# Set-up of a graph-attention layer: the output projection as three products on split operands, low parts made by GpSimd, another order

## The chip, the cores and the metric

The kernel runs on all 8 cores of one Trainium2 chip. Each core computes 1024 of the 8192 rows of the output; the cores don't exchange anything. The time is that of the slowest core in device microseconds. PE is TensorE, DVE is VectorE, ACT is ScalarE, POOL is GpSimd, SP is the queue that issues the DMAs.

## What is computed

```python
Wh = h @ W
e = Wh @ a_src + (Wh @ a_dst).T                      # leaky ReLU, masked by adj, softmax over 8192 columns
h_attn = softmax(e) @ Wh
h_enh = silu(ln(Wh @ fe1_w + fe1_b)) @ fe2_w + fe2_b
B, C, dt = split(Wh @ W_bcdt + b_bcdt)
ab = softmax(dt + A) * B @ abp_w + abp_b
hs = Wh * ab
h_part, z = split(hs @ W_hz + b_hz)
hs = (h_part * silu(z) + h_part * D) @ out_w + out_b  # the output projection
hs = hs * (1.0 + C @ cp_w + cp_b)
g = sigmoid(silu(ln(concat(h_attn, hs) @ g1_w + g1_b)) @ g2_w + g2_b)
x = ln(x + ln(g * h_attn + (1 - g) * hs + h_enh))
```

N is 8192, h has 256 columns, z and h_part have 512 each (four pieces of 128), all in float32.

## The kernel before

There are three stages, written by hand for each engine as a list of calls: `before` (the set-up), `attend` (the attention over 64 tiles of 128 source rows) and `after`. Each engine runs its list in order; semaphores join them. The change lies in `before`, with two waits in `attend`.

Products that must be exact to float32 are made of three passes in the faster format fp32r: an operand is split into a high part (a copy rounded to fp32r, made by ACT) and a low part (operand minus high part, made by DVE), and TensorE adds hi*hi, lo*hi and hi*lo (`product`, L131 to L133). The output projection (`out_part`, L408) is not split: it multiplies the raw float32 operands `out_w` and `sz`, and each such matmul shows as two MATMUL records.

The set-up works on two groups g of 512 of the core's own rows. In order: Wh; dt, B and the C row; the softmax over dt (`softmax`, `shares`, `a_turn`); `ab`, `abp`, `h0` (hs before W_hz, split by `h0_high` and `h0_low`); then for each of the four pieces m `hz(g, m)` on PE (z first, then h_part, 12 matmuls), `z_silu` and `add_D` on ACT, `u_product(g, m)` on DVE (into `sz`); then `out_part`. W_hz is split by `high_hz` (ACT) and `low_hz` (DVE, L554). Each hz piece takes two of the eight PSUM banks, so a fifth piece waits for the first one's `u_product`.

Meanwhile DVE computes `scores` for all 8192 rows: 64 tiles of 128x256, one SCALAR_TENSOR_TENSOR each (L570), with both inputs (`x_sb`, `wd`) in SBUF. These calls lie between the others in DVE's list; `scores(h)` is four tiles. When all 64 are made, their extremes go through TensorE twice (`turn_extremes`, `spread_extremes`), the factors `f`, `q` and `r` follow (L632 to L647), and then the first weights of the attention, `weight(0)` on DVE (L899) and `w_high(0)` on ACT (L831). Tile 0 on PE (L791) waits for these and, by PE's own order, for the end of `out_part(1, 4)`.

x arrives in 16 pieces through eight slots; SP refills a slot when its scores are made. GpSimd makes the identity matrix at the start and has nothing more to do until the last stage.

## Time and profile before

| what | value |
|---|---|
| median of 3 runs | 338.74 us (335.64 to 372.95) |
| the profiled execution | 337.97 us; span of its slowest core 335.8 us, clock 0.994 |
| spans of the 8 cores | 332.7 to 335.8 us |
| PE busy | 322.8 us (96%), 2281 instructions |
| DVE busy | 297.4 us (89%) |
| ACT busy | 227.1 us (68%) |
| POOL busy | 23.6 us (7%), 47 instructions |
| set-up | 0 to 69.9 us, tile 0 starts at 69.87 |
| attention | 69.9 to about 257 us |

The span counts from the first to the last instruction of the slowest core; the execution's own time is 2.2 us more. A row of a timeline gives start, duration, engine, line, operation and tiles, and in brackets the idle time before it and what ended it. Instructions on an engine overlap a little, so a row's duration is some 0.08 us more than its step to the next one.

### The profile page before, as it was taken

The page shows a single profiled execution, that of the slowest core. Times are in us where ns is not written, and L with a number is a line of the kernel's source. Part 1 is how long each engine was busy: PE and PEld are TensorE (multiplying, and loading weights), DVE is VectorE, ACT ScalarE, POOL GpSimd, SP SyncE. Part 2 cuts the span into 40 slices and gives each one's busy share as a digit, 9 for nine tenths or more (in the row PEclk, how much of TensorE's full clock was granted, in tenths as well). Part 3 has the DMA queues.
Part 4 walks back from the last instruction along what each step waited for, and adds up shares of the span by engine and source line. Part 5 has one row for each costly group of instructions (what it writes and reads, how often), then busy time and mean ns, then how long its engine had stood idle before and what let it go on. Part 6 is the DMA issues. An engine that isn't in the chain of part 4 may idle for free.

```text
span 335.8 us, 6391 instructions; the slowest of 8 cores (332.7 to 335.8 us)
## 1 busy us (share of the span) xinstructions
PE 322.8 (96%) x2281; PEld 295.2 (88%) x2281; DVE 297.4 (89%) x544; ACT 227.1 (68%) x415; POOL 23.6 (7%) x47
## 2 busy tenths in 40 slices
...
GB/s 171 305 315 290 190 264 302 332 289 277 318 304 296 305 339 312 325 325 315 294 346 305 332 296 307 181 265 243 2 6 0 0 2 0 2 34 2 0 33 62
DMA packets 21414, 69.55 MB, mean 207 GB/s; under 512 B 2178, under 2 KB 7042, under 8 KB 17284
## 3 DMA queue, kind: packets, MB, share of 16 engines
...
HBM read 68.05 MB, written 1.06 MB: 206 GB/s over the span
## 4 chain that ended last, share of the span: by engine, by line
PE 91%; ACT 3%; DVE 2%; DMA 1%; issue 1%; POOLq 0%; POOL 0%; SPq 0%; DVEq 0%; ACTq 0%
PE ps L795 18%; PE ps L791 18%; PE ps L792 18%; PE ps L408 4%; PE ps L1133 3%; PE ps L1135 3%; PE ps L1134 3%; PE ps L131 3%; PE ps L132 3%; PE ps L133 3%; PE ps L1145 2%; PE ps L1158 2%; PE ps L1156 2%; PE ps L1157 2%; DMA early_xt_raw<-xt_own 1%
## 5 line engine op out<-in xcount | busy, mean ns | idle before, releaser
L791 PE MATMUL ps<-ring_g_hi,ring_w_hi 128*128 128x258 f32 x504 | 122.9, 282 | 0.0
L792 PE MATMUL ps<-ring_g_lo,ring_w_hi 128*128 128x256 f32 x504 | 122.2, 281 | 0.0
L831 ACT ACTIVATE ring_w_hi<-ring_m 128x1024 fp32r<-128x1024 f32 x64 | 67.8, 1059 | 40.7 <-DVE ring_m L899 21.2
L791 PEld LDWEIGHTS ps<-ring_g_hi,ring_w_hi 128*128 128x128 f32 x504 | 94.9, 188 | 0.3 <-issue 0.2
L792 PEld LDWEIGHTS ps<-ring_g_lo,ring_w_hi 128*128 128x128 f32 x504 | 94.7, 188 | 0.2 <-issue 0.2
L899 DVE SCALAR_TENSOR_TENSOR ring_m<-he,q_all,ring_adj 128x1024 f32<-128x1024 f32 x64 | 81.8, 1278 | 0.0
L905 DVE SCALAR_TENSOR_TENSOR ring_w_lo<-ring_m,ring_w_hi 128x1024 fp32r<-128x1024 f32 x64 | 78.0, 1218 | 0.7 <-ACT ring_w_hi L831 0.7
L795 PE MATMUL ps<-ring_g_hi,ring_w_lo 128*128 128x258 f32 x504 | 70.8, 282 | 0.0
L795 PEld LDWEIGHTS ps<-ring_g_hi,ring_w_lo 128*128 128x128 f32 x504 | 64.6, 189 | 0.0
L818 ACT ACTIVATE ring_x_in<-ring_x_in,f_all 128x256 f32<-128x256 f32 x64 | 31.9, 501 | 0.0
L570 DVE SCALAR_TENSOR_TENSOR early_junk<-early_x_sb,early_wd 128x256 f32<-128x256 f32 x64 | 22.9, 422 | 0.0
L911 DVE TENSOR_TENSOR ring_g_lo<-ring_x_in,ring_g_hi 128x512 fp32r<-128x512 f32 x32 | 22.0, 686 | 0.9 <-ACT ring_g_hi L825 0.6
L1078 POOL TENSOR_SCALAR gate_rs<-gate_y_mv 128x2 f32<-128x2 f32 x8 | 2.2, 280 | 287.4 <-DVE gate_y_mv L1313 287.4
L1230 ACT ACTIVATE gate_v_raw<-ps,columns_sb 128x256 f32<-128x256 f32 x32 | 16.6, 561 | 8.2 <-PE ps L1145 8.2
L825 ACT CAST ring_g_hi<-ring_x_in 128x512 fp32r<-128x512 f32 x32 | 19.8, 619 | 0.0
L1223 ACT ACTIVATE gate_y<-gate_y,gate_off,gate_rs 128x512 f32<-128x512 f32 x16 | 12.7, 810 | 7.3 <-DVE gate_off L1317 7.3
L851 ACT ACTIVATE ring_xt_slot<-ring_xt_slot 128x1024 f32<-128x1024 f32 x16 | 16.8, 1049 | 0.0
L408 PE MATMUL ps<-long_sz,long_out_w 128*128 128x512 f32 x32 | 14.4, 598 | 0.1
L1305 DVE TENSOR_TENSOR gate_y<-ps,ring_bias 128x512 f32<-128x512 f32 x16 | 10.9, 679 | 3.3 <-PE ps L1135 3.1
L131 PE MATMUL ps<-long_h_hi,long_W_hz_hi 128*128 128x512 f32 x32 | 12.9, 403 | 0.0
L1322 DVE TENSOR_TENSOR gate_v_lo<-gate_v_raw,gate_v_hi 128x512 fp32r<-128x512 f32 x16 | 10.9, 680 | 2.1 <-ACT gate_v_hi L1234 2.0
L133 PE MATMUL ps<-long_h_lo,long_W_hz_hi 128*128 128x512 f32 x32 | 12.5, 390 | 0.0
...
## 6 DMA issues: line engine op xcount, KB each, us to landing
...
```

Of the source, the lines that this page charges most:

```text
L131: nc.tensor.matmul(out, w_hi[:, k, cols], a_hi(k), start=(k == 0), stop=False)
L133: last = nc.tensor.matmul(out, w_hi[:, k, cols], a_lo(k), start=False, stop=(k == K - 1))
L408: last = nc.tensor.matmul(outs[g][b], raw["out_w"][:, k, b * P:(b + 1) * P], sz[:, g, k], start=(k == 0), stop=(k == DK - 1))
L570: stt(out=junk[:, n % 2], in0=x_sb[:, c % X_SLOTS, h % 2 * HALF + k], scalar=1.0, in1=wd[:, :], op0=ALU.mult, op1=ALU.mult, accum_out=d_al ...
L791: nc.tensor.matmul(ps[:, s, 0:FE], w, g_hi[:, c % GC, k], start=begin, stop=False)
L792: nc.tensor.matmul(ps[:, s, 0:F], w, g_lo[:, c % GC, k], start=False, stop=False)
L795: last = nc.tensor.matmul(ps[:, s, 0:FE], w_lo[:, t % WS, s * P:(s + 1) * P], g_hi[:, c % GC, k], start=False, stop=False)
L818: nc.scalar.activation(g, g, ACT.Copy, scale=f_all[:, t, 0:1]).then_inc(sem["g"], 1)
L831: nc.scalar.activation(w_hi[:, t % WS], m[:, t % MS], ACT.Relu).then_inc(sem["w_hi"], 1)
L899: stt(out=m[:, t % MS], in0=r_bc, scalar=q_all[:, t:t + 1], in1=a, op0=ALU.max, op1=ALU.min).then_inc(sem["m"], 1)
L905: stt(out=w_lo[:, t % WS], in0=m[:, t % MS], scalar=0.0, in1=w_hi[:, t % WS].bitcast(F32), op0=ALU.max, op1=ALU.subtract).then_inc(sem["w_ ...
L911: nc.vector.tensor_tensor(g_lo[:, c % GC], x_in[:, c % XS], g_hi[:, c % GC, :, 0:F].bitcast(F32), ALU.subtract).then_inc(sem["g_lo"], 1)
```

## The change

The output projection is split like the other products: `high_out` (ACT) and `low_out` (POOL) split `out_w`, `u_high` (ACT) and `u_low` (POOL, over `sz` in place) split each of the eight 128x512 pieces of u; `out_part` makes three fp32r matmuls for each raw one. `low_hz` moves from DVE to POOL. A semaphore `pool_lows` counts POOL's eleven subtractions. ACT loads the table of Exp ahead (`exp_table`). The lists of PE, ACT and DVE are written in another order: `scores(a, b)` now takes any range of tiles, seven between two `u_product` instead of mostly eight, `u_product(1, 2)` and `u_product(1, 3)` stand in the chain of the extremes, `abp(1)` behind `hz(0, 0)`. Since `u_hi` lies where the attention has its buffers, the first `g_high` (ACT) and the first load of `xt_slices` (SP) wait for `out_mm`.

```diff
-HALVES = {"W": 1, "dt": 3, "b": 4, "W_hz": 5}
-
-
-JOBS = [("wh", 0), ("wh", 1), ("wd", 0), ("dt", 0), ("wc", 0), ("b", 0), ("dt_turn", 0), ("dt", 1), ("b", 1), ("dt_turn", 1), ("a_turn", 0), ("sc", 0),
-        ("abp", 0), ("a_turn", 1), ("sc", 1), ("abp", 1), ("hz0", 0), ("hz1", 0), ("hz2", 0), ("hz3", 0),
+HALVES = {"W": 1, "dt": 3, "b": 4, "W_hz": 5, "out_w": 7}
+POOL_LOWS = {"W_hz": 1, "out_w": 3, "u": 4}
...
+        def low_hz(k):
+            pool.wait_ge(sem["weight_hi"], HALVES["W_hz"] + k)
+            nc.gpsimd.tensor_tensor(lo["W_hz"][:, k], raw["W_hz"][:, k], hi["W_hz"][:, k].bitcast(F32), ALU.subtract).then_inc(sem["pool_lows"], 1)
+
+        def low_out():
+            pool.wait_ge(sem["weight_hi"], HALVES["out_w"])
+            nc.gpsimd.tensor_tensor(lo["out_w"][:, :, :], raw["out_w"], hi["out_w"][:, :, :].bitcast(F32), ALU.subtract).then_inc(sem["pool_lows"], 1)
+
+        def u_low(g, m):
+            pool.wait_ge(sem["u_hi"], g * DK + m + 1)
+            nc.gpsimd.tensor_tensor(u_lo[:, g, m], sz[:, g, m], u_hi[:, g, m].bitcast(F32), ALU.subtract).then_inc(sem["pool_lows"], 1)
+
+        low_hz(0), low_hz(1), low_out()
+        for g in range(GROUPS):
+            for m in range(DK):
+                u_low(g, m)
...
-                pe.wait_ge(sem["weight_lo"], HALVES["W_hz"] + k)
+                pe.wait_ge(sem["pool_lows"], POOL_LOWS["W_hz"] + k)
...
-            pe.wait_ge(sem["in_out_w"], 16)
             if out_made[g] == 0:
                 outs[g] = [bank(pe, "out", g, b, "hs", g * FK + b + 1) for b in range(FK)]
             for k in range(out_made[g], upto):
-                pe.wait_ge(sem["u"], g * DK + k + 1)
+                pe.wait_ge(sem["u_hi"], g * DK + k + 1)
+                pe.wait_ge(sem["pool_lows"], POOL_LOWS["out_w"])
                 for b in range(FK):
-                    last = nc.tensor.matmul(outs[g][b], raw["out_w"][:, k, b * P:(b + 1) * P], sz[:, g, k], start=(k == 0), stop=(k == DK - 1))
+                    cols = slice(b * P, (b + 1) * P)
+                    nc.tensor.matmul(outs[g][b], hi["out_w"][:, k, cols], u_hi[:, g, k], start=(k == 0), stop=False)
+                    nc.tensor.matmul(outs[g][b], lo["out_w"][:, k, cols], u_hi[:, g, k], start=False, stop=False)
+                pe.wait_ge(sem["pool_lows"], POOL_LOWS["u"] + g * DK + k)
+                for b in range(FK):
+                    last = nc.tensor.matmul(outs[g][b], hi["out_w"][:, k, b * P:(b + 1) * P], u_lo[:, g, k], start=False, stop=(k == DK - 1))
                 last.then_inc(sem["out_mm"], 1)
...
-        dt(0), constants(), b_part(0), dt_turn(0), dt(1), b_part(1), dt_turn(1), a_turn(0), sc_rows(0), abp(0), a_turn(1), sc_rows(1), abp(1)
-        hz(0, 0), hz(0, 1), hz(0, 2), hz(0, 3), hz(1, 0), hz(1, 1), hz(1, 2), hz(1, 3)
+        dt(0), constants(), dt_turn(0), dt(1), b_part(0), b_part(1), a_turn(0), dt_turn(1), abp(0), sc_rows(0), sc_rows(1), a_turn(1)
+        hz(0, 0), abp(1), hz(0, 1), hz(0, 2), hz(0, 3), hz(1, 0), hz(1, 1), hz(1, 2), hz(1, 3)
         out_part(0, 3), turn_extremes(), out_part(0, 4), spread_extremes(), out_part(1, 4)
...
+        def high_out():
+            act.wait_ge(sem["in_out_w"], 16)
+            nc.scalar.copy(hi["out_w"][:, :, :], raw["out_w"]).then_inc(sem["weight_hi"], 1)
+
+        def u_high(g, m):
+            act.wait_ge(sem["u"], g * DK + m + 1)
+            nc.scalar.copy(u_hi[:, g, m], sz[:, g, m]).then_inc(sem["u_hi"], 1)
+
+        def exp_table():
+
+            nc.scalar.activation(dt_b[:, :], dt_b[:, :], ACT.Exp, scale=0.0)
...
-        high_bcdt(2 * S), wh_high(1, 0), wh_copy(1, 0), wd_copy(), wh_high(1, 1), wh_copy(1, 1), high_bcdt(0), dt_copy(0), c_high(), softmax(0), dt_copy(1)
-        b_copy(0), high_hz(0), high_hz(1), softmax(1), b_copy(1), row_copy(0), h0_high(0, 0), h0_high(0, 1), row_copy(1), z_silu(0, 0)
-        h0_high(1, 0), add_D(0, 0), h0_high(1, 1), z_silu(0, 1), add_D(0, 1), z_silu(0, 2), add_D(0, 2), z_silu(0, 3), add_D(0, 3)
-        z_silu(1, 0), add_D(1, 0), z_silu(1, 1), add_D(1, 1), z_silu(1, 2), add_D(1, 2), z_silu(1, 3), add_D(1, 3)
+        high_bcdt(2 * S), wh_high(1, 0), wh_copy(1, 0), wd_copy(), wh_high(1, 1), wh_copy(1, 1), dt_copy(0), high_bcdt(0), c_high(), softmax(0), dt_copy(1)
+        b_copy(0), high_hz(0), b_copy(1), high_hz(1), softmax(1), h0_high(0, 0), h0_high(0, 1), row_copy(0), row_copy(1), z_silu(0, 0), add_D(0, 0)
+        h0_high(1, 0), h0_high(1, 1), z_silu(0, 1), add_D(0, 1), high_out(), u_high(0, 0), z_silu(0, 2), add_D(0, 2), u_high(0, 1), z_silu(0, 3), add_D(0, 3)
+        u_high(0, 2), z_silu(1, 0), add_D(1, 0), u_high(0, 3), z_silu(1, 1), add_D(1, 1), u_high(1, 0), z_silu(1, 2), add_D(1, 2), u_high(1, 1)
+        z_silu(1, 3), add_D(1, 3), exp_table(), u_high(1, 2), u_high(1, 3)
...
-        wh_low(1, 0), wh_low(1, 1), low_bcdt("b", 0), scores(0), maximum(0), scores(1), c_weights(), shares(0), maximum(1), low_hz(0), ab(0)
-        low_hz(1), shares(1), h0(0, 0), h0(0, 1), ab(1), h0_low(0, 0), h0_low(0, 1), h0(1, 0), scores(2), h0(1, 1), h0_low(1, 0), h0_low(1, 1)
-        scores(3), scores(4), scores(5), u_product(0, 0), scores(6), u_product(0, 1), scores(7), scores(8), u_product(0, 2), scores(9), scores(10)
-        u_product(0, 3), scores(11), scores(12), u_product(1, 0), scores(13), scores(14), u_product(1, 1), scores(15)
+        wh_low(1, 0), wh_low(1, 1), scores(0, 2), maximum(0), low_bcdt("b", 0), scores(2, 5), shares(0), c_weights(), scores(5, 8), ab(0), maximum(1)
+        scores(8, 9), h0(0, 0), h0(0, 1), shares(1), h0_low(0, 0), h0_low(0, 1), ab(1), scores(9, 14), h0(1, 0), scores(14, 15), h0(1, 1)
+        scores(15, 18), h0_low(1, 0), scores(18, 20), h0_low(1, 1), scores(20, 24), u_product(0, 0), scores(24, 31), u_product(0, 1), scores(31, 38)
+        u_product(0, 2), scores(38, 45), u_product(0, 3), scores(45, 52), u_product(1, 0), scores(52, 59), u_product(1, 1), scores(59, 64)
...
+        u_product(1, 2)
...
+                    if i == 0:
+                        sp.wait_ge(sem["out_mm"], GROUPS * DK)
...
+            if c == 0:
+                act.wait_ge(sem["out_mm"], DK)
```

What stands on VectorE around the `h0` of group 0, before (L554 with `long_W_hz_lo` is `low_hz`, L586 `ab`, L575 `maximum`, L581 `shares`, L591 `h0`):

```order
L575 TENSOR_REDUCE early_st<-ps 128x4
L554 TENSOR_TENSOR long_W_hz_lo<-long_W_hz_raw,long_W_hz_hi 128x1024
L586 TENSOR_TENSOR early_bb<-ps,early_bb 128x512
L554 TENSOR_TENSOR long_W_hz_lo<-long_W_hz_raw,long_W_hz_hi 128x1024
L579 RECIPROCAL early_st<-early_st 128x4
L581 TENSOR_TENSOR early_e<-early_e,early_st 128x512
L591 SCALAR_TENSOR_TENSOR long_wh<-ps,columns_sb,long_wh 128x512 x2
```

The same place of the change (L602 is `scores`, L618 `ab`, L607 `maximum`, L623 `h0`, L613 `shares`):

```order
L602 SCALAR_TENSOR_TENSOR early_junk,d_all<-early_x_sb,early_wd 128x256 x3
L618 TENSOR_TENSOR early_bb<-ps,early_bb 128x512
L607 TENSOR_REDUCE early_st<-ps 128x4
L602 SCALAR_TENSOR_TENSOR early_junk,d_all<-early_x_sb,early_wd 128x256
L623 SCALAR_TENSOR_TENSOR long_wh<-ps,columns_sb,long_wh 128x512 x2
L611 RECIPROCAL early_st<-early_st 128x4
L613 TENSOR_TENSOR early_e<-early_e,early_st 128x512
```

The two `low_hz` are gone, four scores stand around `ab` and `maximum`, and `h0` comes before the shares of group 1.

VectorE from the last `u_product` but three to the spread extremes, before (L570 `scores`, L599 `u_product`, L621 to L632 the extremes):

```order
L599 SCALAR_TENSOR_TENSOR long_sz<-ps,columns_sb,long_sz 128x512
L570 SCALAR_TENSOR_TENSOR early_junk,d_all<-early_x_sb,early_wd 128x256 x8
L599 SCALAR_TENSOR_TENSOR long_sz<-ps,columns_sb,long_sz 128x512
L570 SCALAR_TENSOR_TENSOR early_junk,d_all<-early_x_sb,early_wd 128x256 x4
L621 TENSOR_REDUCE loc<-d_all 128x1
L622 TENSOR_REDUCE loc<-d_all 128x1
L624 TENSOR_SCALAR loc<-loc 128x1
L626 TENSOR_REDUCE early_pair<-ps 2x1
L628 TENSOR_SCALAR early_both<-ident,early_pair 2x2
L599 SCALAR_TENSOR_TENSOR long_sz<-ps,columns_sb,long_sz 128x512
L632 COPY ext<-ps 128x2
```

and of the change (L602 `scores`, L631 `u_product`, L653 to L665 the extremes):

```order
L631 SCALAR_TENSOR_TENSOR long_sz<-ps,columns_sb,long_sz 128x512
L602 SCALAR_TENSOR_TENSOR early_junk,d_all<-early_x_sb,early_wd 128x256 x7
L631 SCALAR_TENSOR_TENSOR long_sz<-ps,columns_sb,long_sz 128x512
L602 SCALAR_TENSOR_TENSOR early_junk,d_all<-early_x_sb,early_wd 128x256 x5
L653 TENSOR_REDUCE loc<-d_all 128x1
L654 TENSOR_REDUCE loc<-d_all 128x1
L656 TENSOR_SCALAR loc<-loc 128x1
L631 SCALAR_TENSOR_TENSOR long_sz<-ps,columns_sb,long_sz 128x512
L659 TENSOR_REDUCE early_pair<-ps 2x1
L661 TENSOR_SCALAR early_both<-ident,early_pair 2x2
L631 SCALAR_TENSOR_TENSOR long_sz<-ps,columns_sb,long_sz 128x512
L665 COPY ext<-ps 128x2
```

Seven scores stand between two products, and the last two products stand inside the chain of the extremes, ahead of L659 and of L665. GpSimd's new work, between the identity and the attention:

```order
L295 AFFINE_SELECT ident<-ident 128x128
L300 TENSOR_TENSOR long_W_hz_lo<-long_W_hz_raw,long_W_hz_hi 128x1024 x2
L304 TENSOR_TENSOR long_out_w_lo<-long_out_w_raw,long_out_w_hi 128x1024
L308 TENSOR_TENSOR long_u_lo<-long_sz,early_u_hi 128x512 x8
L801 TENSOR_LOAD flag
```

Eleven subtractions, all with both inputs in SBUF, have come to an engine that had none there.

## Rows read from the trace of the kernel before

**Rows 1.** By stages: length; busy PE, PEld, DVE, ACT, POOL (instructions); clock, DMA share, GB/s.
```profile
33.40:55.80 22.40, 22.37 (x98) 17.98 (x96) 21.27 (x98) 12.85 (x19) 0.00 (x0) 1.00 0.84 246
...
73.30:257.00 183.70, 183.70 (x1534) 183.08 (x1534) 177.79 (x188) 136.45 (x245) 0.00 (x0) 1.00 0.81 264
```

**Rows 2.** Timeline of TensorE, from the first W_hz product to tile 0.
```profile
33.39 0.80 PE L131 MATMUL ps<-long_h_hi,long_W_hz_hi 128*128 128x512 f32 x1
...
55.83 5.39 PE L408 MATMUL ps<-long_sz,long_out_w 128*128 128x512 f32 x12
...
61.16 1.89 PE L408 MATMUL ps<-long_sz,long_out_w 128*128 128x512 f32 x4
...
63.30 7.13 PE L408 MATMUL ps<-long_sz,long_out_w 128*128 128x512 f32 x16
69.87 0.68 PE L791 MATMUL ps<-ring_g_hi,ring_w_hi 128*128 128x258 f32 x1
```

**Rows 3.** Timeline of VectorE and ScalarE, from the last scores to tile 0.
```profile
60.29 0.09 DVE L570 DVE_READ_ACCUMULATOR early_junk<-early_x_sb,early_wd 128x1 f32 x1
...
61.37 0.28 DVE L626 TENSOR_REDUCE early_pair<-ps 2x1 f32<-2x128 f32 x1 [0.42 <-PE ps L416]
...
67.05 1.27 DVE L899 SCALAR_TENSOR_TENSOR ring_m<-he,q_all,ring_adj 128x1024 f32<-128x1024 f32 x1
...
68.36 1.06 ACT L831 ACTIVATE ring_w_hi<-ring_m 128x1024 fp32r<-128x1024 f32 x1 [0.79 <-DVE ring_m L899]
```

**Rows 4.** Groups by line and form: output<-inputs, count, busy us, mean ns, idle before.
```profile
L478 ACT CAST long_h_hi<-long_wh 128x512 fp32r<-128x512 f32 x4 | 2.5, 615 | 1.1 <-DVE long_wh L591 1.1
...
L554 DVE TENSOR_TENSOR long_W_hz_lo<-long_W_hz_raw,long_W_hz_hi 128x1024 fp32r<-128x1024 f32 x2 | 2.4, 1219 | 0.1
```

**Rows 5.** Timeline of VectorE: idle times, then the pace of scores and u_product.
```profile
21.85 0.69 DVE L575 TENSOR_REDUCE early_st<-ps 128x4 f32<-128x512 f32 x1 [0.81 <-PE ps L375]
...
37.75 0.69 DVE L554 TENSOR_TENSOR long_h_lo<-long_wh,long_h_hi 128x512 fp32r<-128x512 f32 x1 [0.44 <-ACT long_h_hi L478]
...
42.51 0.75 DVE L599 SCALAR_TENSOR_TENSOR long_sz<-ps,columns_sb,long_sz 128x512 f32<-128x512 f32 x1
...
54.83 0.75 DVE L599 SCALAR_TENSOR_TENSOR long_sz<-ps,columns_sb,long_sz 128x512 f32<-128x512 f32 x1
...
58.25 0.75 DVE L599 SCALAR_TENSOR_TENSOR long_sz<-ps,columns_sb,long_sz 128x512 f32<-128x512 f32 x1
```

**Rows 6.** Timeline of GpSimd in the last stage.
```profile
273.44 0.74 POOL L1072 TENSOR_TENSOR late_x_own<-late_x_own,late_ln_b 128x256 f32<-128x256 f32 x1
...
281.15 1.25 POOL L1072 TENSOR_TENSOR late_x_own<-late_x_own,late_ln_b 128x256 f32<-128x256 f32 x1
...
294.25 0.22 POOL L1086 TENSOR_SCALAR gate_sd<-gate_mv 128x2 f32<-128x2 f32 x1 [1.89 <-DVE gate_mv L1349]
...
323.80 0.77 POOL L1086 TENSOR_SCALAR gate_sd<-gate_mv 128x2 f32<-128x2 f32 x1 [2.68 <-DVE gate_mv L1349]
```

**Rows 7.** Timeline of VectorE beside those GpSimd instructions.
```profile
273.50 0.69 DVE L1317 SCALAR_TENSOR_TENSOR gate_off<-gate_y_mv,gate_rs 128x2 f32<-128x2 f32 x1 [1.15 <-POOL gate_rs L1080]
...
278.47 0.16 DVE L1317 SCALAR_TENSOR_TENSOR gate_off<-gate_y_mv,gate_rs 128x2 f32<-128x2 f32 x1
...
281.13 0.68 DVE L1322 TENSOR_TENSOR gate_v_lo<-gate_v_raw,gate_v_hi 128x512 fp32r<-128x512 f32 x1
...
323.80 0.69 DVE L1322 TENSOR_TENSOR gate_v_lo<-gate_v_raw,gate_v_hi 128x512 fp32r<-128x512 f32 x1
324.41 0.42 DVE L1342 SCALAR_TENSOR_TENSOR gate_tg<-gate_tg,he 128x256 f32<-128x256 f32 x1
```

**Rows 8.** By stages, at the end (columns as in rows 1).
```profile
326.00:328.00 2.00, 1.14 (x11) 0.95 (x9) 2.00 (x9) 0.00 (x0) 0.00 (x0) 1.00 0.19 66
328.00:330.00 2.00, 0.00 (x0) 0.00 (x0) 1.90 (x10) 0.10 (x1) 1.57 (x4) 1.00 0.00 0
...
332.00:334.00 2.00, 0.00 (x0) 0.00 (x0) 0.82 (x4) 0.60 (x1) 0.81 (x2) 0.50 0.15 51
```

More of the change, by code:

```diff
@@ L214, in before @@
             arena = second if n in ("W_hz", "out_w") else first
-            if n == "out_w":
-                raw[n] = arena.place(n, [P, k, c])[:, :, :]
-                continue
             hi[n] = arena.place(n + "_hi", [P, k, c], F32R)
```

29 lines of the change are left out of this document (15 added, 14 removed).

## The prediction

> **What bounds the kernel now.** I read the view by stages first, then the timelines of the set-up, then the last stage's timeline for how GpSimd and VectorE get on. In the attention PE is busy all the time (183.70 of 183.70 us) and the W_hz stage is the same (22.37 of 22.40) [rows 1]. So the attention keeps its length, and the change is worth what it does to the start of tile 0, 69.87 us [rows 2]. Two chains meet there. PE's own: the W_hz products from 33.39 to 55.83, then the raw output projection, whose last 16 records run from 63.30 into tile 0 [rows 2]. The other is VectorE's: the last score ends at 60.4, the extremes go through PE, the first weights are begun at 67.05, and ACT has rounded them at 68.36 + 1.06 = 69.42 [rows 3]. The second chain is only 0.45 us ahead of the first. A gain on PE alone is therefore worth next to nothing; both chains must move, and a loss on either counts in full.
>
> **The change, part by part.** *Output projection.* 96 hz matmuls take 55.83 - 33.39 = 22.4 us, 0.23 each; 16 raw ones take (69.87 - 63.30) / 8 = 0.82 to 5.33 / 6 = 0.89 each [rows 2]. Three passes cost 0.69, so PE saves 16 x 0.13 to 0.20 = 2.1 to 3.2 us. PE also gets to hz earlier, as `abp(1)` moves behind `hz(0, 0)`.
>
> *ACT* gains one 128x1024 copy and eight of 128x512 at 0.62 [rows 4], some 6 us, in a stretch where it is busy 12.85 of 22.40 [rows 1]. That is covered; without the cover it would delay `z_silu` and so PE by as much. Each `u_high` waits for `u_product`, and ACT's later `z_silu` stand behind it: ACT now goes at VectorE's pace. The Exp table is loaded ahead; before it was too. The two waits in `attend` are for output products done before tile 0: nothing. Behind SP's wait stand the loads of chunk 5 on, with four chunks in hand: nothing.
>
> *VectorE without GpSimd.* It loses two `low_hz` of 1219 ns, 2.3 us [rows 4]. It stood idle four times between 21.85 and 37.75, 2.3 us together (the first 0.81, the last 0.44) [rows 5], and scores are put into such gaps; but up to `u_product(0, 0)` there are 24 scores as before, and the chain a_turn, ab, abp, h0 keeps its waits. I take 0.3 of it (bounds 0 and 2.3). `u_product(0, 0)` goes from 42.51 [rows 5] to 39.9. A product of 0.75 steps 0.66 (rows overlap by some 0.08), and from one at 54.83 to the next at 58.25, with eight scores, are 3.42, so a score steps 0.345 [rows 5].
>
> *GpSimd beside VectorE.* This is the term that decides. An undisturbed GpSimd subtraction or addition of 128x256 with both inputs in SBUF takes 0.74 us, a tiny instruction 0.22 [rows 6]. That makes (0.74 - 0.22) / 256 = 2.0 ns per column: 1.26 us for 128x512, 2.3 for 128x1024 (bounds 0.74 and, in proportion, 1.48 and 2.96). While the one at 273.44 ran, VectorE's 128x2 instruction at 273.50, also with two SBUF inputs, took 0.69 instead of 0.16 and ended as GpSimd did [rows 6, 7]. The other way round, VectorE's two-input subtraction at 281.13 made GpSimd's next take 1.25 instead of 0.74 [rows 6, 7]. So the two exclude each other; VectorE is held for GpSimd's time less 0.14, which is 1.12 us per `u_low` and 2.16 per 128x1024. Who wins in VectorE's unbroken run of scores? At 323.80 a GpSimd instruction met a two-input subtraction, took 0.77 instead of 0.22, and so got in at about 324.35, before VectorE's next two-input instruction at 324.41 [rows 6, 7]. GpSimd waits for one instruction, not for the run. Scores read `x_sb` and `wd`, both in SBUF: every `u_low` that meets scores stops them for 1.12 us. Instructions that read PSUM (ab, maximum, h0, u_product) I take as not held.
>
> The rule against this change is in the Trainium skill, "SBUF — State Buffer", section "Who interferes with whom": a VectorE instruction with two SBUF inputs contends with a GpSimd instruction that reads SBUF, and whoever starts second is blocked for the whole instruction. By that rule, the trace agrees (0.69 against 0.16). Its price for a GpSimd tensor_tensor stands in "GPSIMD Engine Reference", "Elementwise — side-by-side cycle accounting": about 2.6 cycles per element at 1.2 GHz, by which 128x512 would be an estimated 1.1 us plus dispatch, and the sum below would hardly change.
>
> *The sum.* Up to `u_product(0, 0)` three 128x1024 subtractions hold the port for 6.5 us. The two `low_hz` (4.3) fall beside ab, maximum and two h0 (0.6 + 0.6 + 1.3 = 2.5 of PSUM work) and into the idle time still left, of which I take 1.4: 0.4 is lost. `low_out` falls into scores: 2.2. Sum 2.6 (bounds 0 and 6.5): the product comes at 42.5. Then five steps of seven scores, a product and a held `u_low`, 7 x 0.345 + 0.66 + 1.12 = 4.20, against 3.1 without and 3.42 before: 21.0, `u_product(1, 1)` at 63.5. Then 0.66 + 5 x 0.345 + 1.12 = 3.5: scores end at 67.0, 6.6 late. From there to the rounded weights it was 69.42 - 60.4 = 9.0. Off it go 0.66 (`u_product(1, 3)` no longer stands before the weights) and 0.4 (two split products, 1.4, stand ahead of the spread in place of two raw ones, 1.8 [rows 2]); on it come 0.25 (`u_product(1, 2)`, 0.66, in a wait of 0.42 [rows 3]) and what the last two `u_low` hold: the 128x1 instructions L634 and L640 read SBUF twice, as the held one at 273.50 did; between 0 and 2.2, I take 1.5. Tail 9.7. Weights are ready at 76.7, tile 0 starts at 76.8, **6.9 us late**. PE's last product needs `u_low(1, 3)` by about 71.6; with 24 passes from 69.5 it ends at 75.0, so it isn't the bound. The profiled execution's own time was 337.97, so 344.9; I say **345**. The runs shown have a median of 338.74, 0.8 above that execution.
>
> **Rivals.** *A: GpSimd costs VectorE nothing.* For it: GpSimd was in nobody's way in the set-up, and the engines meet in only a few places of this trace. Against it: rows 7. Then 39.9 + 5 x 3.08 + 2.4 = 57.7, tail 9.0 - 0.8 = 8.2, weights at 65.9; PE, with its 2.1 to 3.2 us and the earlier hz, ends its products at 65.5 to 66.6. Tile 0 at 66.2, 3.7 early: 334.3, not slower. It decides wherever a `u_low` costs VectorE under about 0.3 us each.
>
> *B: VectorE's run of scores keeps GpSimd out* until a product that reads PSUM comes (0.66 of 1.12 hidden). Six `u_low` then cost 0.5 each, 3 us, the early three some 1.3, the tail 1.5 as before: 3.7 of gain turns into 2.5 late, 340.5. Against it: 323.80.
>
> *C: the forecast's waits bring more.* With VectorE at 4.20 per piece and PE needing 12 x 0.23 = 2.8, PE waits 1.4 per piece, and some 3 us before the output products, the extremes and tile 0. At the trace's end PE has its last work at 326.00 + 1.14; the granted clock was still 1.00 (2.4 GHz) up to 330.00, and 0.50 (1.2 GHz) from 332.00 on [rows 8]. One gap of over 4 us would put the following tile at half speed: about 3 us more, 348.
>
> **How the numbers follow.** The forecast gets 0.65, with its own range 342.5 to 347.5 (the tail's hold from 0 to 2.2, GpSimd's 1.26 from 1.0 to 1.48 with eleven of them, less or more cover for `low_hz`). A gets 0.15, B 0.10, C 0.10. The range 337 to 349 leaves out A and little else. A change of 2%, about what a measurement of this kernel can tell from none, is 6.8 us, so the likeliest case lies on the bound: half of it (0.33) and most of C make slower 0.43; the other half, A and B make within 2% 0.54; faster by over 2% would need 331, below every case: 0.03.
>
> **What the changed profile would show.** Right: GpSimd rows of about 1.26 and 2.3 us, more where they had to wait; `scores` with a median of 0.42 and about eight of them from 1.2 to 2.6 us; `u_product` every 4.2 us; last score at 67; idle PE before hz pieces and before tile 0, which starts at 76.8 with ACT's first rounded weights as the last wait; `out_part` passes 0.23 apart; the attention's stretch unchanged. Wrong: scores that all take 0.42 beside GpSimd (A), GpSimd rows of 3 us with unhurt scores (B), a granted clock under 1 between 60 and 80 (C), or a tile 0 that waits for `u_low`.

## The result, and the profile after

The changed kernel takes **343.88 us** (median), the kernel before in the same session 339.74. The ratio is 1.017, with a 95% interval of 1.013 to 1.021: slower, and the interval holds the 2% bound. In some executions of any kernel here the cores of a die are granted a lower clock and take some per cent longer; the medians count these in, but the ratios, and e2's 354.63 and e3's 340.4 in the table below, leave them out. The profiled execution took 343.53 us, beside 337.97 before: 5.6 us more.

First the stages of the changed kernel, on its slowest core, with the columns of [rows 1].

```profile
33.40:55.80 22.40, 19.96 (x84) 15.21 (x83) 22.12 (x75) 9.95 (x16) 6.86 (x4) 1.00 0.73 230
55.80:66.20 10.40, 7.02 (x23) 4.95 (x21) 10.40 (x38) 5.90 (x9) 4.32 (x3) 0.84 0.84 271
66.20:75.86 9.66, 7.80 (x33) 5.87 (x34) 9.07 (x23) 6.72 (x14) 2.54 (x2) 1.00 0.80 271
75.86:257.00 181.14, 181.13 (x1520) 181.06 (x1521) 176.19 (x175) 135.70 (x241) 0.00 (x0) 1.00 0.85 269
```

TensorE, busy 22.37 of 22.40 us in the W_hz stage before [rows 1], is now busy 19.96; VectorE is busy 22.12. The attention is untouched: from tile 0 to the end are 341.4 - 75.86 = 265.5 us, and were 335.8 - 69.87 = 265.9. So the whole loss lies ahead of tile 0. There is GpSimd, whose timeline was empty here before:

```profile
23.56 4.91 POOL L300 TENSOR_TENSOR long_W_hz_lo<-long_W_hz_raw,long_W_hz_hi 128x1024 fp32r<-128x1024 f32 x2 [22.06 <-ACT long_W_hz_hi L463]
38.45 2.51 POOL L304 TENSOR_TENSOR long_out_w_lo<-long_out_w_raw,long_out_w_hi 128x1024 fp32r<-128x1024 f32 x1 [9.98 <-ACT long_out_w_hi L467]
43.33 1.46 POOL L308 TENSOR_TENSOR long_u_lo<-long_sz,early_u_hi 128x512 fp32r<-128x512 f32 x1 [2.37 <-ACT early_u_hi L471]
...
68.24 2.54 POOL L308 TENSOR_TENSOR long_u_lo<-long_sz,early_u_hi 128x512 fp32r<-128x512 f32 x2 [2.62 <-ACT early_u_hi L471]
```

And VectorE beside it, in its timeline (the partners of [rows 3] and [rows 5]):

```profile
19.05 0.69 DVE L607 TENSOR_REDUCE early_st<-ps 128x4 f32<-128x512 f32 x1 [0.30 <-PE ps L393]
...
23.69 0.69 DVE L618 TENSOR_TENSOR early_bb<-ps,early_bb 128x512 f32<-128x512 f32 x1
...
24.89 1.30 DVE L602 SCALAR_TENSOR_TENSOR early_junk<-early_x_sb,early_wd 128x256 f32<-128x256 f32 x1
...
26.13 1.40 DVE L623 SCALAR_TENSOR_TENSOR long_wh<-ps,columns_sb,long_wh 128x512 f32<-128x512 f32 x2
...
38.62 2.61 DVE L602 SCALAR_TENSOR_TENSOR early_junk<-early_x_sb,early_wd 128x256 f32<-128x256 f32 x1
...
41.86 0.74 DVE L631 SCALAR_TENSOR_TENSOR long_sz<-ps,columns_sb,long_sz 128x512 f32<-128x512 f32 x1
...
43.21 0.41 DVE L602 SCALAR_TENSOR_TENSOR early_junk<-early_x_sb,early_wd 128x256 f32<-128x256 f32 x1
...
43.56 1.51 DVE L602 SCALAR_TENSOR_TENSOR early_junk<-early_x_sb,early_wd 128x256 f32<-128x256 f32 x1
...
46.04 0.74 DVE L631 SCALAR_TENSOR_TENSOR long_sz<-ps,columns_sb,long_sz 128x512 f32<-128x512 f32 x1
...
66.17 0.08 DVE L602 DVE_READ_ACCUMULATOR early_junk<-early_x_sb,early_wd 128x1 f32 x1
...
69.15 0.39 DVE L667 TENSOR_TENSOR rng<-ext 128x1 f32<-128x1 f32 x1
...
69.82 0.97 DVE L673 SCALAR_TENSOR_TENSOR rng<-ext,rng 128x1 f32<-128x1 f32 x1
...
73.14 1.28 DVE L935 SCALAR_TENSOR_TENSOR ring_m<-he,q_all,ring_adj 128x1024 f32<-128x1024 f32 x1
```

There are three things to see. First, a score takes 0.41 us, but the one at 43.56, begun 0.23 us after GpSimd's subtraction, takes 1.51 and ends at 45.07, 0.28 after it in the records. One score behind each of the first six `u_product` is held like this, and `low_out` and a `low_hz` hold one each (2.61 and 1.30). So the step from one `u_product` to the next is 46.04 - 41.86 = 4.18 us, where [rows 5] had 3.42 with one score more. Second, what has an input in PSUM is not held: beside the two `low_hz` (23.56 to 28.47) `ab` takes 0.69 and two `h0` 1.40, as before, and the last `u_product`, at 67.86, takes 0.73 although a `u_low` begins at 68.24. Third, two operations on one element, L667 and L673, take 0.39 and 0.97 instead of 0.16, because GpSimd makes its last two low parts just then.

ScalarE rounds the first weights from 74.45 on, its timeline says, and TensorE's shows where all this arrives:

```profile
74.45 1.06 ACT L867 ACTIVATE ring_w_hi<-ring_m 128x1024 fp32r<-128x1024 f32 x1 [0.29 <-DVE ring_m L935]
```

```profile
55.18 0.50 PE L132 MATMUL ps<-long_h_hi,long_W_hz_hi 128*128 128x512 f32 x1 [1.14 <-DVE long_sz L631]
59.38 0.47 PE L427 MATMUL ps<-early_u_hi,long_out_w_hi 128*128 128x512 f32 x1 [2.54 <-issue]
66.88 0.27 PE L439 MATMUL ps<-ident,loc 128*2 128x128 f32 x1 [1.52 <-DVE loc L656]
...
74.05 0.63 PE L431 MATMUL ps<-long_u_lo,long_out_w_hi 128*128 128x512 f32 x2
75.86 0.36 PE L825 MATMUL ps<-ring_g_hi,ring_w_hi 128*128 128x258 f32 x1 [1.19 <-ACT ring_w_hi L867]
```

TensorE has waits of 1.1 to 2.5 us now that it had not. The one of 2.54 us, for which the profile names no releaser, ends right behind VectorE's fifth `u_product` (58.54 + 0.74), and two others end behind work of VectorE. Tile 0 starts at 75.86 [69.87 in rows 2] behind ScalarE's rounded weights, though the last output product ended 1.2 us earlier. VectorE's groups by line say the same in one row:

```profile
L602 DVE SCALAR_TENSOR_TENSOR early_junk<-early_x_sb,early_wd 128x256 f32<-128x256 f32 x64 | 32.7, 565 | 0.0
```

Mean 565 ns over 64 scores, of which eight were held.

**A measure for small differences.** Cores start their first product 1 to 2 us apart, as their first loads land, and the slowest core is partly the latest. So I also give the *set-up*: from the first product on x to the first record of tile 0, the median of the eight cores in their timelines. Before 61.95 us, after 68.88: 6.9 more. Behind tile 0 every core of every kernel here takes 265.4 to 266.5.

### The profile page after: what moved, and what is told of

Read it like the earlier page. It is cut to its first block, busy times and chain, and to the rows that moved or that the text cites. A ratio compares the mean times of both kernels' runs of the same rounds, so it can differ in the third digit from the quotient of the medians.

```text
span 341.4 us, 6458 instructions; the slowest of 8 cores (339.7 to 341.4 us)
## 1 busy us (share of the span) xinstructions
PE 321.2 (94%) x2297; PEld 297.5 (87%) x2297; DVE 306.4 (90%) x542; ACT 232.9 (68%) x425; POOL 41.9 (12%) x58
## 3 DMA queue, kind: packets, MB, share of 16 engines
HBM read 68.05 MB, written 1.06 MB: 202 GB/s over the span
## 4 chain that ended last, share of the span: by engine, by line
PE 81%; DVE 11%; issue 4%; ACT 2%; DMA 2%; DVEq 0%; POOLq 0%; POOL 0%; SPq 0%; ACTq 0%
PE ps L829 18%; PE ps L825 18%; PE ps L826 17%; DVE early_junk L602 6%; PE ps L1169 3%; PE ps L1171 3%; PE ps L1170 3%; PE ps L1181 2%; PE ps L1192 2%; PE ps L1194 2%; PE ps L1193 2%; PE ps L132 2%; DMA early_xt_raw<-xt_own 2%; PE ps L134 1%; PE ps L133 1%
## 5 line engine op out<-in xcount | busy, mean ns | idle before, releaser
L602 DVE SCALAR_TENSOR_TENSOR early_junk<-early_x_sb,early_wd 128x256 f32<-128x256 f32 x64 | 32.7, 565 | 0.0
L471 ACT CAST early_u_hi<-long_sz 128x512 fp32r<-128x512 f32 x8 | 5.0, 621 | 16.3 <-DVE long_sz L631 16.3
L308 POOL TENSOR_TENSOR long_u_lo<-long_sz,early_u_hi 128x512 fp32r<-128x512 f32 x8 | 11.2, 1405 | 18.6 <-ACT early_u_hi L471 18.6
```

The costliest lines, as they stand in the source:

```text
L602: stt(out=junk[:, n % 2], in0=x_sb[:, h // 2 % X_SLOTS, h % 2 * HALF + k], scalar=1.0, in1=wd[:, :], op0=ALU.mult, op1=ALU.mult, accum_out ...
```

## The experiments

All ratios are to the kernel before.

| kernel | median us | ratio [95%] | set-up us |
|---|---|---|---|
| changed kernel | 343.88 | 1.017 [1.013, 1.021] | 68.88 |
| e1 fills | 334.72 | 0.992 [0.989, 0.995] | 59.47 |
| e2 u_low twice | 354.63 (one run) | - | 75.91 |
| e3 low parts on VectorE | 340.4 | 1.008 [1.004, 1.013] | 65.59 |
| e4 wd in PSUM | 336.24 | 0.996 [0.992, 1.000] | 60.49 |
| e5 order only | 337.59 | 0.999 [0.995, 1.002] | 61.28 |
| e6 wd and ext in PSUM | 336.05 | 0.994 [0.990, 0.997] | 60.24 |
| e7 as e6, raw output | 336.02 | 0.996 [0.993, 0.999] | 60.78 |
| e8 before, W_hz by GpSimd | 341.03 | 1.008 [1.005, 1.012] | 64.61 |
| e9 one input | 338.82 | 1.003 [1.000, 1.007] | 62.61 |
| e10 last u_low on VectorE | 335.45 | 0.995 [0.992, 0.998] | 59.51 |
| e11 before, W_hz filled | 336.39 | 0.997 [0.994, 1.000] | 61.45 |

The kernel before took 337.4 to 338.1 us (medians) in these sessions. All ratios lie within 2% of 1: as times most of these kernels can hardly be told from the kernel before, so the argument goes by set-ups and rows.

### e1: is it GpSimd's reading?

```diff
-            nc.gpsimd.tensor_tensor(u_lo[:, g, m], sz[:, g, m], u_hi[:, g, m].bitcast(F32), ALU.subtract)
+            nc.gpsimd.memset(u_lo[:, g, m].bitcast(F32), 0.0)
```

(and the same for `low_hz` and `low_out`)

> The changed kernel, with GpSimd's eleven subtractions replaced by fills with zero of the same tiles, at the same places and behind the same waits: GpSimd still runs and writes SBUF, but reads nothing. (The low parts are zero, so two of the products are left out in effect, though TensorE does them all.) Theory 1, the price is VectorE being held while GpSimd reads two SBUF inputs: in the changed kernel's trace the held scores took 1.30, 2.61 and six times 1.50 us instead of 0.42, one W_h low part 1.37 instead of 0.69; that is 10.3 us of holding before the scores end at 66.2. No score is held here, the scores end near 57, and TensorE, no longer VectorE, limits the stretch: the first output tile at 66 to 68 instead of 75.9, so 334 to 336 us. Theory 2, the price is the new order of the set-up (each piece passes from VectorE to ScalarE to GpSimd to TensorE) and not the holding: the chain has the same links, a fill of 128x512 at most as long as the 1.44 us of a subtraction, and 342 to 344 us stay. Theory 3, GpSimd's writes hold VectorE too: some scores are still longer than 0.42 us, and the time lies between, 337 to 341.

Measured: 334.72 us, the profiled execution 334.33, its tile 0 at 66.57. First a row of VectorE's groups (it has 62 of the 64 scores), then two rows of its timeline and one of GpSimd's, then TensorE's up to tile 0:

```profile
L602 DVE SCALAR_TENSOR_TENSOR early_junk<-early_x_sb,early_wd 128x256 f32<-128x256 f32 x62 | 22.4, 415 | 0.0
```

```profile
19.89 0.69 DVE L607 TENSOR_REDUCE early_st<-ps 128x4 f32<-128x512 f32 x1 [0.30 <-PE ps L393]
...
40.12 0.74 DVE L631 SCALAR_TENSOR_TENSOR long_sz<-ps,columns_sb,long_sz 128x512 f32<-128x512 f32 x1
```

```profile
44.66 0.53 POOL L308 MEMSET long_u_lo<- 128x512 f32 x1 [2.55 <-ACT early_u_hi L471]
```

```profile
60.59 0.50 PE L427 MATMUL ps<-early_u_hi,long_out_w_hi 128*128 128x512 f32 x1
...
65.79 0.63 PE L431 MATMUL ps<-long_u_lo,long_out_w_hi 128*128 128x512 f32 x2
66.57 0.36 PE L825 MATMUL ps<-ring_g_hi,ring_w_hi 128*128 128x258 f32 x1 [0.15 <-issue]
```

With the same links from engine to engine, no score is held and TensorE runs into tile 0 almost without a wait (0.15 us). Theory 1 holds: 9.4 us of set-up go with GpSimd's reading; the new order, which is still there, keeps none of them. A fill is also shorter than a subtraction (0.53 us for 128x512 beside 1.44), which e1 alone leaves as a rival; e9, whose instructions take 1.64 us, and e4, whose subtractions stay, speak against it.

### e2: twice the dose

```diff
         def u_low(g, m):
             pool.wait_ge(sem["u_hi"], g * DK + m + 1)
+            if (g, m) < (1, 2):
+                nc.gpsimd.tensor_tensor((hs[:, m // 2] if g == 0 else keep["he"][:, 1])[:, m % 2 * COLS:(m % 2 + 1) * COLS], sz[:, g, m], u_hi[:, g, m].bitcast(F32), ALU.subtract)
```

> The changed kernel, with each of the six subtractions of u that run beside the scores done twice by GpSimd, the first into a tile that nothing reads yet. Theory 1 (holding): every pair holds VectorE twice, by 1.1 us more per piece; the step from one u_product to the next grows from 4.17 to 5.2 to 5.3 us, the scores end 6.5 us later (near 72.7), and the time is 349.5 to 350.5 us. Theory 2 (the chain of the pieces): GpSimd is free 2.7 us of each 4.17, so a second subtraction of 1.44 us fits in that gap; only TensorE's last product of a piece starts 1.4 us later, and nothing waits for it but the last: 343 to 345 us.

GpSimd's timeline on the slowest core:

```profile
46.78 1.46 POOL L309 TENSOR_TENSOR hs<-long_sz,early_u_hi 128x512 f32<-128x512 f32 x1 [2.38 <-ACT early_u_hi L473]
48.21 1.46 POOL L310 TENSOR_TENSOR long_u_lo<-long_sz,early_u_hi 128x512 fp32r<-128x512 f32 x1
52.05 1.47 POOL L309 TENSOR_TENSOR hs<-long_sz,early_u_hi 128x512 f32<-128x512 f32 x1 [2.38 <-ACT early_u_hi L473]
```

The step is 52.05 - 46.78 = 5.27 us, as theory 1 has it, and the set-up is 7.0 us longer than the changed kernel's (6.5 expected). GpSimd's idle time was no room: it can't be filled without stopping VectorE. The time, 354.6, is 4 us above what was expected. The spans of the eight cores run from 346.5 to 348.9, which fits the expectation, but for core 7 with 352.4. Most of that is its start: its first product on x comes at 8.07 us (5.4 to 7.1 on the others), and from there to VectorE's first `maximum` it takes 14.44 us, where the median is 12.37. The rest is in its stages:

```profile
74.00:78.00 4.00, 1.21 (x4) 1.02 (x5) 3.90 (x11) 2.35 (x4) 1.88 (x2) 0.70 0.19 53
78.00:82.00 4.00, 4.00 (x11) 2.85 (x10) 2.07 (x9) 1.52 (x6) 2.50 (x2) 0.50 0.91 304
```

TensorE had waited 5.21 us for the extremes and then ran its output products at a granted clock of 0.50, the lower of its two levels (1.2 GHz): 11 instructions in 4 us, where core 2 does 18 at 1.00 in such a stretch. From the last score to tile 0 core 7 takes 10.7 us and core 2 9.6: the lower clock costs 1.1 us there. Core 2 had waited 3.63 us for the extremes and its clock stayed at 1.00.

### e3: the same subtractions on VectorE

All eleven moved to VectorE, `u_low` four scores behind its `u_product`:

```diff
-        u_product(0, 1), scores(31, 38)
+        scores(24, 28), u_low(0, 0), scores(28, 31), u_product(0, 1), scores(31, 35), u_low(0, 1), scores(35, 38)
```

> The changed kernel with all eleven subtractions on VectorE, each u_low four scores behind its u_product, so that ScalarE's rounding lies beside scores; GpSimd does nothing there. Theory 1 (holding): a u_low costs VectorE its own time, about 0.62 us (a 128x512 cast took 0.615 us, a 128x1024 subtraction 1.22), instead of 1.09 us of holding; eight of them save 3.8 us, low_out saves 1.0 (1.22 for 2.19), the two of W_hz cost 0.9 more (2.44 for 1.56): 3.9 us less, near 339.6 us, and no score above 0.45 us. Theory 2 (GpSimd holds nothing that matters, VectorE has the time to do more): 3 x 1.22 + 8 x 0.62 = 8.6 us of work are added to VectorE, the engine that TensorE waits for, and the time rises to about 352 us.

Measured: set-up 65.59, 3.3 less than with GpSimd, 340.4 us. A `u_low` takes 0.685 us on VectorE, and held it for 1.10 when GpSimd made it. Theory 1 holds (3.9 us expected), and theory 2's 352 us is far off. For VectorE, doing the work is cheaper than letting GpSimd do it. But it is still 0.8% slower than before: on either engine the low parts are VectorE's time.

### e4 and e6: take the second SBUF input away from VectorE

```diff
-                stt(out=junk[:, n % 2], in0=x_sb[:, h // 2 % X_SLOTS, h % 2 * HALF + k], scalar=1.0, in1=wd[:, :], op0=ALU.mult, op1=ALU.mult,
+                stt(out=junk[:, n % 2], in0=x_sb[:, h // 2 % X_SLOTS, h % 2 * HALF + k], scalar=1.0, in1=made("wd", 0)[:, 0:F], op0=ALU.mult, op1=ALU.mult,
```

> The changed kernel with the scores reading their second input, the row wd, from the PSUM bank in which TensorE made it, instead of its copy in SBUF (the bank is kept for it, the other jobs turn over seven banks instead of eight). GpSimd's subtractions stay as they are. Theory 1, VectorE and GpSimd exclude each other only where both have two inputs in SBUF: no score is held, GpSimd's subtractions run beside them, and the scores end earlier by the 10.3 us of holding, less what a PSUM input adds to each of 64 scores (unknown; VectorE's rows with one input in PSUM are up to 0.06 us longer than those from SBUF of 128x256, 3.8 us in all): about 6.5 us less, 336 to 338 us, and 334 if nothing is added. Rival, what counts is that VectorE reads SBUF at all: the scores are held as before, and the time is 343.5 us or up to 4 us more.

```profile
L605 DVE SCALAR_TENSOR_TENSOR early_junk<-early_x_sb,ps 128x256 f32<-128x256 f32 x62 | 22.1, 412 | 0.0
```

```profile
L311 POOL TENSOR_TENSOR long_u_lo<-long_sz,early_u_hi 128x512 fp32r<-128x512 f32 x8 | 10.3, 1292 | 11.1 <-ACT early_u_hi L474 11.1
```

GpSimd still reads both its inputs in SBUF, and yet scores take 412 ns in the mean, not more than from SBUF (415 in e1), and GpSimd's subtractions 1.30 instead of 1.44. That scores are no longer held is theory 1; the rival is out. The set-up falls by 8.4 us, more than the 6.5 expected, since the price I allowed for PSUM isn't there. (The row has 62 of the 64 scores.) What is left shows in VectorE's timeline: L670 0.43 and L676 0.97, the two one-element operations. e6 feeds these from PSUM as well:

```diff
-        nc.vector.tensor_tensor(rng[:, 0:1], ext[:, 0:1], ext[:, 1:2], ALU.add)
+        nc.vector.tensor_tensor(rng[:, 0:1], made("ext", 0)[:, 0:1], ext[:, 1:2], ALU.add)
```

> The kernel in which the scores read wd from PSUM, and in addition the two one-element operations behind the maxima (ext[0] + ext[1], and -ext[0] * rng) take ext[0] from PSUM, so that neither has two inputs in SBUF. In the trace with wd in PSUM alone these two took 0.43 and 0.97 us instead of 0.16 each while GpSimd made the last two low parts, and the first output tile waited 1.22 us for its weights. Theory: both return to 0.16, 1.1 us go from the path, the first tile comes at 67.1 instead of 68.2, and the time is 335.1 us. Rival (ScalarE's waits or GpSimd's last subtraction set that end, not the two operations): 336.2 us stay.

VectorE's timeline in e6, on its slowest core:

```profile
60.24 0.16 DVE L670 TENSOR_TENSOR rng<-ps,ext 128x1 f32<-128x1 f32 x1
...
60.69 0.16 DVE L676 SCALAR_TENSOR_TENSOR rng<-ps,rng 128x1 f32<-128x1 f32 x1
60.77 0.32 DVE L677 TENSOR_SCALAR dsh<-d_all,ext 128x64 f32<-128x64 f32 x1
61.01 1.83 DVE L680 TENSOR_SCALAR he<-s_bc,ext 128x1024 f32<-128x1024 f32 x1
62.76 0.21 DVE L682 TENSOR_TENSOR f_all<-f_all,f_hi 128x64 f32<-128x64 f32 x1
```

Both are back at 0.16, and the hold moved on to where GpSimd's last two subtractions (59.76 to 62.29) still run: L680, a `tensor_scalar` with **one** large SBUF input, which covers 128x1024 in 0.75 us undisturbed, now takes 1.83. Of the 1.1 us expected 0.25 arrived in the set-up (60.49 to 60.24), and the time, 336.05, is the rival's 336.2 and not 335.1: the operations did return to 0.16, but neither theory had the hold moving on.

### e10: the last subtraction

```diff
+        dve.wait_ge(sem["u_hi"], GROUPS * DK)
+        nc.vector.tensor_tensor(u_lo[:, 1, 3], sz[:, 1, 3], u_hi[:, 1, 3].bitcast(F32), ALU.subtract).then_inc(sem["last_low"], 1)
```

> The run with wd and ext in PSUM, with the last of the eight subtractions of u moved from GpSimd to VectorE, behind the two operations on he and f_lo. In that run's trace the hold that the two one-element operations had lost came back one instruction later: the clamp of he, a tensor_scalar of 128x1024 with one SBUF input, took 1.83 us instead of 0.75, until GpSimd's last subtraction was nearly done. Theory: without the eighth subtraction GpSimd is done when the clamp starts; VectorE gains 1.08 us and pays 0.62 for the subtraction, so 0.4 to 0.5 us less: the set-up, from the first matmul on x to the first output tile, in the median of the cores 59.8 us instead of 60.24, and 335.6 us. Rival (TensorE's output products set that end): no change, 336.0.

L683 (the clamp) takes 0.75 again; the set-up is 59.51, a little less than the 59.8 expected and as short as with fills (59.47), the time 335.45. The rival is out. By the ratios e6 and e10 can't be told apart; both are faster than the kernel before, by 0.5 to 0.65%, with intervals that exclude no change. That is the change made to work, at 8.4 us less than as it was written, though its gain over the kernel before lies far within 2%.

### e5 and e7: what order and split products are worth

e5 is the changed order with `raw["out_w"]` and `sz` multiplied directly and `low_hz` on VectorE; e7 is e6 with raw output products.

> The changed kernel's order of the set-up on every engine, but the output projection as one raw float32 product per block again, and the low parts of W_hz on VectorE: GpSimd does nothing of the change. Theory 1 (the order costs nothing, holding was the price): with the fills the first output tile came at 66.6 us, straight behind TensorE's last output product, so TensorE bounds the stretch; raw products put back the 2.1 to 3.2 us that the sixteen of them at 0.82 to 0.89 us take beyond 48 at 0.23, so about 2.1 to 3.2 more than the 334.7 of the fills: 336.8 to 337.9 us, at or just under the 337.9 of the kernel before. Rival (the new order itself costs, and the three products paid for it): 339 us or more.

> The same as the run with wd and ext in PSUM, but with raw float32 output products (no high and low parts of u and out_w); GpSimd makes the low parts of W_hz only. It tells what the three split products are worth once nothing is held. Theory (TensorE bounds the end of the set-up): 2.1 to 3.2 us more than with split products, 337.2 to 338.3 us. Rival (VectorE and ScalarE bound it, so that TensorE's saving is hidden, and the parts of u are only work): 334.5 to 335.5 us.

TensorE's timeline in e5:

```profile
62.60 7.13 PE L410 MATMUL ps<-long_sz,long_out_w_raw 128*128 128x512 f32 x16
69.17 0.68 PE L808 MATMUL ps<-ring_g_hi,ring_w_hi 128*128 128x258 f32 x1
```

The order alone gives 0.7 us of set-up (61.95 to 61.28), within the noise of its time (ratio 0.999). So it costs nothing, as theory 1 has it: 336.8 to 337.9 us expected, 337.59 measured. The split products, from the extremes' spread to tile 0, take 66.57 - 60.59 = 6.0 us in e1 where the raw ones take 69.17 - 62.60 = 6.6. Over both groups they are worth 1.8 us of set-up (e5 to e1) or 1.3 (e7 to e1, e7 to e10), and 0.5 in e6, where the held clamp eats the rest. That is under the 2.1 to 3.2 us that the products save on TensorE. So e7's theory missed (337.2 to 338.3 expected, 336.02 measured), and so did its rival (334.5 to 335.5). With split products TensorE has waits again (in e10 0.74 us for the first weights, on its slowest core), where e7 has none from 45 us on; that this takes the rest of the saving is argued, no run isolates it.

### e8 and e11: the W_hz part alone

```diff
-        wh_low(1, 0), wh_low(1, 1), low_bcdt("b", 0), scores(0), maximum(0), scores(1), c_weights(), shares(0), maximum(1), low_hz(0), ab(0)
-        low_hz(1), shares(1), h0(0, 0), h0(0, 1), ab(1), h0_low(0, 0), h0_low(0, 1), h0(1, 0), scores(2), h0(1, 1), h0_low(1, 0), h0_low(1, 1)
+        wh_low(1, 0), wh_low(1, 1), low_bcdt("b", 0), scores(0), maximum(0), scores(1), c_weights(), shares(0), maximum(1), ab(0)
+        shares(1), h0(0, 0), h0(0, 1), ab(1), h0_low(0, 0), h0_low(0, 1), h0(1, 0), scores(2), h0(1, 1), h0_low(1, 0), h0_low(1, 1)
```

(with the two subtractions on GpSimd; in e11 they are fills)

> The kernel before, with one part of the change alone: the two low parts of W_hz are made by GpSimd, at the same place as in the changed kernel. VectorE no longer spends 2 x 1.22 us. In the changed kernel's trace the two subtractions took 4.91 us on GpSimd, and held VectorE by 0.88 us in a score and 0.68 us in another operation. Theory (a subtraction holds VectorE for one instruction with two SBUF inputs, not for as long as GpSimd works): VectorE gains 2.44 - 1.56 = 0.9 us, TensorE waits a little for the later low parts, and the time is 337 to 338.5 us beside 337.9. Rival (GpSimd's 4.9 us are VectorE's loss in full): 2.5 us more, 340.4 us.

> The kernel before with the two low parts of W_hz left to GpSimd, as fills with zero, so that GpSimd reads nothing (these low parts are left out in effect). With subtractions there this order came out 0.8% slower than before: in the trace VectorE stood idle for 1.86 us where its two subtractions had lain between two waits, and then one multiplication of the softmax took 2.71 us instead of 0.69. Theory 1 (the hold is the price, the idle time is only a wait that had been filled): the multiplication takes 0.69 us, 2.0 us come back, and the set-up takes 62.6 us in the median of the cores instead of 64.6, 338 to 339 us. Rival (what costs is that TensorE gets the low parts later, or VectorE's order): 340 to 341 us stay.

e8 is 0.8% slower than before, its set-up 2.7 us longer. VectorE's timeline in e8, core 3:

```profile
25.56 0.18 DVE L582 RECIPROCAL early_st<-early_st 128x4 f32<-128x4 f32 x1 [1.86 <-ACT early_e L474]
25.77 2.71 DVE L584 TENSOR_TENSOR early_e<-early_e,early_st 128x512 f32<-128x512 f32 x1
```

and in e11, core 3:

```profile
25.86 0.18 DVE L582 RECIPROCAL early_st<-early_st 128x4 f32<-128x4 f32 x1 [1.86 <-ACT early_e L474]
26.07 0.69 DVE L584 TENSOR_TENSOR early_e<-early_e,early_st 128x512 f32<-128x512 f32 x1
```

Taking `low_hz` off VectorE freed little: most of the 2.4 us had lain where it now waits 1.86 us for ScalarE. The wait is there in e11 too, whose set-up is 0.5 us shorter than before (61.45 to 61.95). Theory 1 of e11 holds in its rows, and its set-up is shorter than the 62.6 expected. The hold of 2.0 us is what costs, and it falls on the product for which TensorE waits. But e8's set-up is 3.2 us longer than e11's, not 2.0. The stages of e8, core 3, have the rest:

```profile
28.00:30.00 2.00, 1.47 (x8) 0.85 (x9) 2.00 (x4) 0.79 (x2) 0.00 (x0) 0.88 1.05 349
30.00:32.00 2.00, 2.00 (x5) 0.79 (x4) 1.59 (x3) 1.05 (x2) 0.00 (x0) 0.50 1.01 292
32.00:34.00 2.00, 2.00 (x6) 0.94 (x5) 0.90 (x2) 1.36 (x2) 0.00 (x0) 0.77 0.57 218
```

TensorE stood idle for 2.62 us, waiting for the held multiplication, and the granted clock was 0.50 up to about 33; in e11 it waited 0.61 there and kept 1.00. The same wait stands on every core of e8, and the clock fell on seven of them. Core 6 kept 1.00, with the same hold:

```profile
26.23 2.71 DVE L584 TENSOR_TENSOR early_e<-early_e,early_st 128x512 f32<-128x512 f32 x1
```

From the first `maximum` to `u_product(0, 0)` core 6 takes 22.15 us, the seven others 23.35 to 23.60, and the cores of e11 20.12 to 20.15. So the hold alone costs 2.0 us, and the lower clock 1.2 to 1.5 on top. The 0.9 us of gain expected of e8 was wrong; the rival's size (340.4, 341.03 measured) came near, but not by its reason.

### e9: one input on GpSimd's side

```diff
+            nc.gpsimd.tensor_scalar(u_lo[:, g, m], sz[:, g, m], 0.0, None, ALU.mult)
```

> The changed kernel with each of GpSimd's eleven subtractions replaced by a multiplication by zero with one SBUF input (tensor_scalar of the raw tile), same tiles, waits and places; the low parts are zero, so two of the three products are left out in effect. VectorE's scores keep two SBUF inputs. Theory 1 (the two engines exclude each other as soon as GpSimd reads SBUF at all): scores are held for as long as these operations run, each u_low's hold is its length less what is left of a running instruction, and the time lies above 337 us. Theory 2 (GpSimd must have two inputs in SBUF to hold VectorE): no score above 0.45 us, the first output tile near 66 us, and 334 to 335.5 us, as with the fills.

GpSimd's and VectorE's timelines in e9, slowest core:

```profile
43.40 1.64 POOL L308 TENSOR_SCALAR long_u_lo<-long_sz 128x512 fp32r<-128x512 f32 x1 [0.64 <-ACT early_u_hi L471]
```

```profile
43.62 0.82 DVE L602 SCALAR_TENSOR_TENSOR early_junk<-early_x_sb,early_wd 128x256 f32<-128x256 f32 x1
```

Neither theory fits. Theory 2 is out: a score is held. Theory 1 has the time right (338.82, over 337) but not the hold: it is 0.41 us, little over a third of what a subtraction costs, and the score ends 0.6 us before GpSimd's instruction does. The set-up lies 3.1 us above the fills. GpSimd with one input seems to hold VectorE only for the first part of its time: its two instructions on W_hz (25.38 to 30.92) held nothing, though VectorE began one with two SBUF inputs, L613, at 29.15, which took its usual 0.69. Why just so long stays open.

## Why the prediction was right, and where it was off

**The mechanism held.** "GpSimd waits for one instruction, not for the run" came true behind each of the six products, and B, in which the run of scores keeps GpSimd out, did not. (B's terms, 3, 1.3 and 1.5 less 3.7, add up to 2.1 us and not to 2.5.) A's world, in which GpSimd holds nothing, exists (e1), and A's price for it was near: 334.3 and tile 0 at 66.2 predicted, 334.33 and 66.57 measured. That the time agrees to 0.03 us is luck, as tile 0 was 0.4 later. The difference between that and the forecast is the hold, as e1, e2 and e4 show from three sides.

**Step by step.** The hold per `u_low`: 1.12 predicted, 1.51 - 0.41 = 1.10 measured. The step per piece: 4.20 predicted, 4.16 to 4.18 measured. `u_product(1, 1)`: 63.5, at 62.70. Scores' end: 67.0, at 66.2. The tail to the rounded weights: 9.7, and 74.45 + 1.06 - 66.2 = 9.3. TensorE's output products: 75.0, at 74.7. Instructions that read PSUM as not held: right. The attention and SP: unchanged, right.

**Where it was off.** (1) The exact hold per `u_low` is partly luck. It was 1.26 less 0.14, but the rows give no 0.14: there a GpSimd instruction of 0.74 held VectorE by 0.69 - 0.16 = 0.53, which is 0.21 less. Measured it is 1.44 less 0.34. GpSimd's time was taken too short and the deduction too small, and the two cancel. GpSimd's own time beside scores from PSUM is 1.30, near the 1.26; the rows of 1.44 probably include its wait for a score. (2) Tile 0 was forecast at 76.8 and came at 75.86. Of these 0.9 us 0.6 lie ahead of `u_product(0, 0)` (42.5 predicted, 41.86 measured). That isn't the term for the three large subtractions, 2.6 us: from the first `maximum` to `u_product(0, 0)` the profiled core takes 41.86 - 19.05 = 22.81 us and e1's 40.12 - 19.89 = 20.23, and every other core of the two agrees within 0.06. That is 2.6 us, as forecast, out of holds of 0.88, 0.68 and 2.19. What differs is the core: from the first product on x to `u_product(0, 0)` the one I worked from took 35.69 us, 1.1 above the median of the eight before (34.59), and the slowest core of the changed kernel takes 34.62, from a first product 0.4 us later. So the forecast for the slowest core owed something to which core that is; the growth of the median set-up by 6.9 us, the same as forecast, doesn't. (3) The tail's hold: 1.5 taken, 0.23 + 0.81 = 1.04 measured; from the rounded weights to tile 0 are 0.35 us where I had 0.1.

**The rule on shared reads.** I took from the Trainium skill, "SBUF — State Buffer", section "Who interferes with whom", that VectorE with two SBUF inputs contends with a GpSimd instruction that reads SBUF. By that rule, the trace agrees: 1.51 us against 0.41, and 0.41 again with one input in PSUM (e4) or with GpSimd only writing (e1), which that section of the Trainium skill also excepts. It lists `tensor_scalar` in a two-port mode among what contends, too, and the trace agrees (L680, one SBUF input, 1.83 against 0.75); I had not used that part. That the later one is blocked for the whole of the other's instruction fits the subtractions (1.10 us of 1.44, begun 0.23 before), not the one-input operation of e9 (0.41 of 1.64): there the measurement decides.

**Rival C** was priced at 3 us for a gap of over 4. By the prediction's own sign, a granted clock under 1 between 60 and 80, it was seen: in the changed kernel the clock fell after a wait of 2.54 us (0.84 in the stage up to 66.2). It cost nothing there, as TensorE waited again before the extremes: on cores 5 and 6 the clock stayed at 1.00 behind that wait and fell only after one of 3.1 us before the extremes, and their set-ups (68.97 and 68.68) are the others' (68.62 to 69.25). So both its condition and its price were off: 1.2 to 1.5 us in e8 and 1.1 on one core of e2, where TensorE is on the path.
